# Decoder layer on eight cores: last unit's values mostly in column groups, tile A's tail stages moved, bias rows early, first queries without tile B's

## The chip, the cores and the metric

The kernel runs on all 8 NeuronCores of one Trainium2 chip (two dies of four cores). The metric is device time in microseconds, that of the slowest core. Each core has TensorE (PE), VectorE (DVE), ScalarE (ACT), GpSimd (POOL) and SyncE (SP); each engine runs its own queue in order, and semaphores tie the queues together.

## The reference

One pre-norm decoder layer over x (4 batches, 512 rows, width 128), in fp32:

```python
x = x + attn(layernorm(x))              # 16 heads of width 8, causal
x = x + xattn(ctx, ctx, layernorm(x))   # one head, 77 context rows
x = x + ffn(layernorm(x))

# attn: scores = relu(q @ k.T) * R_hat, with R_hat = (1 + exp(v)) / (1 + exp(v - w * distance)) per head,
#       causal mask, softmax(scores / sqrt(8)), @ val, @ Wo + bo
# ffn:  flat = its input; xn = its layernorm * ln_scale + ln_bias; xa = xn @ attn_w.T + attn_b + flat
#       h = gelu(xa @ w1[e] + b1[e]);  eo = h @ w2[e] + b2[e];  out = gelu(eo @ next_w.T + next_b)
#       expert e is fixed by the 128-row block
```

## The kernel before, in words

**Tiling.** Two cores share a batch. Each owns two blocks of 128 rows, tile A and tile B, and computes attention for them over the four blocks of its batch, which lie in slots; a slot X holds the block that serves A's or B's queries, by core kind. Heads go in four groups of four (R = 4 heads at once, in 32-row groups of TensorE's array; G = 4 groups). A unit is one head group of one tile pair: units 0 to 3 ("ax") handle X's and A's blocks, units 4 to 7 handle B's; `LAST` is 7.

**First stage.** Rows, projections and small constants come by DMA. DVE takes row statistics, POOL the power -0.5, DVE the norms (`first_norm`, L642), TensorE turns them (`turn_rows`, L908), ACT copies `normT` (L445). DVE also makes two scaled copies of Wq (`wq_x`, L660), ahead of `first_norm(0)`. TensorE then projects keys and queries (L1161 to L1169): three query blocks land in one PSUM bank, the last pair of products (L1168) is tile B's, and one DVE instruction (L668) masks all 384 columns into `q_m[:, 0]` for unit 0. ACT copies the same 384 columns into `q_all` (L459), from which POOL masks units 1 to 3 (`mask_q`, L332). ACT's queue starts with `head_c`, `strip_e` (L432, the gate strip that SP writes to DRAM and loads back in shifted windows, L263 to L275), three gates (L439), and then the `normT` copy.

**The units.** For unit u: `scores` (L964) on TensorE; `gates` (L673) on DVE multiplies by the gate and takes each row's maximum; `shifts` (L729) on DVE clips and subtracts; `turn_unit` (L988) transposes on TensorE and adds the causal mask; `prob` (L492) is ACT's exponential; `values` (L1056) multiplies with v, four heads in four column groups of the array, 24 instructions of 128 columns for a B unit; ACT copies (`o_copy`), TensorE turns back (`turn_context`), ACT saves (`ctx_save`). In TensorE's queue (L1172) scores(u+1) and values(u-1) stand ahead of unit u's turns; scores(u+1) also waits for gates(u), since they share PSUM banks 0 to 3. Side products fill in, among them `wo_keys` (L1051) at the end of unit 5, whose copy `wo_key_copy` (L569) is last in ACT's queue of unit 5.

**Tile A's tail** is placed by `A_AT` (L227): `context_turn` at the start of unit 6 (it waits for `wo_key`), `attn_out` and `xscore` between unit 6's turns.

**The last unit** goes head by head: `turn_last(r)` (L1012) turns three blocks of head r, `last_prob(r)` (L501) is its exponential, and `last_values(r)` (L1031) multiplies with the exponentials as the stationary operand and v as the moving one, 9 columns in each of six instructions per head (fp32 products are issued as pairs). `last_x` (L1024) adds X's part through the identity. The sums stand in PSUM row by row, so that DVE's `context_sum` (L801) divides them straight away.

**The tail**, for A (t = 0) and B (t = 1): `context_turn`, `attn_out`, `xscore`, softmax (`xmax` on DVE, `xprob` on ACT, `xprob_turn` on TensorE), `xout`, residual and statistics on DVE, rstd on POOL, `fnorm` and `flat` (for A on POOL, L399 and L403, for B on DVE), `fnorm_turn`, `fnorm_copy`, `xattn`, `xattn_copy`, `up` (four chunks), gelu (`hidden`), `next_bias` (a two-row product that carries biases, L1141), `next_product`, gelu (`act`), `y`, and the store. `keep_warm` (L903) issues products whose result is not used. The end of TensorE's queue is written out by hand from L1201:

```python
values(LAST - 1); turn_last(0); turn_context(LAST - 1); turn_last(1); last_values(0)
turn_last(2); turn_last(3); last_values(1); last_values(2); last_x(); last_values(3)
```

Of the kernel before, what the change touches and what calls it, by code (L numbers as in the profile page):

```python
# [12 lines left out]
P = 128  # L13
# [26 lines left out]
def decoder_program(nc, rows, proj, small_in, side_in, row_in, w1_in, w2T_in, out, CL, H):  # L40
# [32 lines left out]
    WARM = {"start": 10, "turn": 1}  # L73

    with ExitStack() as ctx:
# [3 lines left out]
        def sem(name):  # L79
# [139 lines left out]
        NORM_BANK, K_BANK, Q_BANK, V_BANK, SIDE_BANK, CONTEXT_BANK = (4, 5), (6, 4), 7, 6, 7, 7  # L219
        SIDE_COLS = {"xkey": slice(0, CL), "xkey_b": slice(CL, 2 * CL), "out_b": slice(2 * CL, 2 * CL + D),  # L220
# [6 lines left out]
        A_AT = {"context": (5, "early"), "context_sum": (5, "late"), "context_turn": (6, "start"),  # L227
                "context_copy": (6, "start"), "attn_out": (6, "early"), "xscore": (6, "mid")}

        def a_tail(u, place):  # L230
# [3 lines left out]
                  "fnorm_turn": 4, "xattn": 6, "next": 4}  # L234
        W2N_UNITS = (2, 3)

        def tail_out(name, t):
            if t == 1:
                return bank[:, B_BANK[name], :]
            if name == "xscore":  # L240
                return bank[:, TAIL_BANK, P:2 * P]
            return bank[:, TAIL_BANK, :]

        LAST = UNITS - 1

# [35 lines left out]
        def _(pool):  # L283
# [96 lines left out]
            def stage(name, t):  # L380
# [18 lines left out]
                elif name == "fnorm":  # L399
                    pool.wait_ge(done["xout_rstd"][t], 1)  # L400
                    pool.tensor_scalar(fnorm[:, t, :], res2[:, t, :], t_mv[:, t, 1, 0:1], t_rstd[:, t, 1, 1:2],
                                       ALU.subtract, ALU.mult).then_inc(done[name][t], 1)
                elif name == "flat":  # L403
                    pool.tensor_scalar(flat[:, t, :], res2[:, t, :], t_mv[:, t, 1, 0:1], t_rstd[:, t, 1, 0:1],
                                       ALU.subtract, ALU.mult).then_inc(done[name][t], 1)

# [6 lines left out]
            stage("fnorm", 0)  # L413
            stage("flat", 0)
# [3 lines left out]
        def _(act):  # L418
# [3 lines left out]
            def load_table(func):  # L422
# [9 lines left out]
            nc.scalar.activation(strip_e[:, :], dist, ACT.Sigmoid, bias=neg_v[:, H:H + 1],  # L432
                                 scale=small[:, SM_SW:SM_SW + 1]).then_inc(strip_ready, 1)
# [11 lines left out]
            nc.scalar.copy(normT[:, 0:2 * P], bank[:, NORM_BANK[0], 0:2 * P]).then_inc(normT_act, 1)  # L445
            make_gate(0, 3)
# [11 lines left out]
            act.wait_ge(q_first, 1)  # L458
            nc.scalar.copy(q_all[:, :], bank[:, Q_BANK, 0:3 * P]).then_inc(q_copied, 1)  # L459
# [54 lines left out]

            def ctx_save(u):
# [10 lines left out]
            def stage(name, t):  # L526
                if name in ("context_copy", "fnorm_copy"):
# [14 lines left out]
                elif name == "hidden":  # L542

                    for c in range(FC):
                        act.wait_ge(done["up"][t], c + 1)
                        nc.scalar.activation(hid[:, t, c * P:(c + 1) * P], bank[:, c, 0:P], ACT.Gelu,  # L546
# [31 lines left out]
            for u in range(LAST):  # L578
                for name in a_tail(u, "start"):
                    stage(name, 0)  # L580
                if u >= 1:
                    o_copy(u - 1)
                prob(u, 0)
# [17 lines left out]
                if u == G + 1:  # L601
                    wo_key_copy()
# [21 lines left out]
        def _(dve):  # L624
# [17 lines left out]
            def first_norm(f):  # L642
                dve.wait_ge(ln_rstd, f + 1)
                for q in (2 * f, 2 * f + 1):
# [12 lines left out]
                              ALU.mult, ALU.mult).then_inc(mask_ready, 1)  # L657
            dve.wait_ge(ld_proj, 16)
# [3 lines left out]
            first_norm(0)  # L662
# [129 lines left out]
            def stage(name, t):  # L792
# [93 lines left out]
            stage("xprob_copy", 1)  # L886
            stage("xout_add", 1)
# [11 lines left out]
        def _(pe):  # L899
# [124 lines left out]
            def last_x():  # L1024

                pe.wait_ge(x_scaled, 1)
                mm(bank[:, 0, 0:(R - 1) * 32].rearrange("p (r w) -> p r w", w=32)[:, :, 0:VW], ident[:, :],
                   part_x[:, 1, 0:R - 1, G - 1, :], start=False, stop=False)
                mm(last_sum(R - 1), ident[:, :], part_x[:, 1, R - 1, G - 1, :], start=False, stop=False)

            def last_values(r):  # L1031

                pe.wait_ge(exped, first_turn(LAST) + r + 1)
# [279 lines left out]
```

## Time and profile before

| | us |
|---|---|
| median of 3 runs | 69.67 (69.48 to 71.72) |
| the profiled execution | 69.83 |
| its span on the slowest core (core 3) | 68.1 |
| spans of the 8 cores | 66.1 to 68.1 |
| busy on core 3: PE / DVE / ACT / POOL | 58.1 / 40.9 / 35.6 / 18.9 |

The profile shows one execution. Busy times are of one engine, and TensorE's include the `keep_warm` products and pipelined overlaps, so they don't say what bounds the end. The chain of waits does: it is followed back from the last instruction, at each step to what released it. Granted clock 1.00 is 2.4 GHz, 0.50 is 1.2 GHz.

### The profile page before, as it was taken

How to read it: one execution, taken by the hardware profiler on the slowest of the kernel's cores; microseconds unless marked ns; L12 is line 12 of the kernel's file. 1: busy time of each engine (PE TensorE's matmuls, PEld its weight loads, DVE VectorE, ACT ScalarE, POOL GpSimd, SP SyncE). 2: the span in 40 equal slices, each digit the busy share in tenths (PEclk: the TensorE clock that was granted, in tenths of full speed). 3: DMA queues.
4: the chain of work that ended last, by engine and by line, in shares of the span. 5: the costliest groups of instructions: out<-in, count | busy, mean ns of one | idle time of the engine just before them, and what ended most of it. 6: DMA issues, size and time to landing. Idle time of an engine off the chain costs nothing.

```text
span 67.8 us, 1546 instructions; the slowest of 8 cores (66.1 to 68.1 us)
## 1 busy us (share of the span) xinstructions
PE 58.6 (86%) x552; PEld 47.7 (70%) x552; DVE 41.7 (62%) x178; ACT 35.7 (53%) x93; POOL 19.3 (28%) x44
## 2 busy tenths in 40 slices
PE   0996697588799999999999699999999999699940
PEld 0995584486575795868757369489988989488930
DVE  0068423999999495999999979616053554442030
ACT  0807987999363484664837514785032082160810
POOL 6719031970870028200550000130003057400000
PEclk9999999999999999999999999999985556999998
DMA  0699840989955998864000000000000000000011
GB/s 0 202 161 249 247 175 3 153 118 129 122 71 114 326 198 137 170 186 156 5 0 0 10 0 0 0 0 0 10 0 0 0 0 5 0 0 0 0 39 39
DMA packets 6347, 5.13 MB, mean 76 GB/s; under 512 B 450, under 2 KB 5954, under 8 KB 6340
## 3 DMA queue, kind: packets, MB, share of 16 engines
q1 hardware_dynamic: 6052, 4.83, 33.8%
q10 hardware_dynamic: 288, 0.21, 1.1%
q8 instruction: 4, 0.07, 0.4%
q14 instruction: 3, 0.02, 0.1%
HBM read 4.85 MB, written 0.19 MB: 74 GB/s over the span
## 4 chain that ended last, share of the span: by engine, by line
PE 69%; DVE 9%; ACT 7%; DMA 6%; issue 4%; ACTq 1%; DVEq 0%
PE bank L1003 11%; PE bank L906 7%; DMA small<-in_small 6%; PE bank L984 5%; DVE zbuf L692 5%; PE bank L1036 4%; PE bank L1069 3%; PE bank L979 3%; PE bank L1138 3%; PE bank L1151 3%; PE bank L1075 3%; ACT probT L498 3%; PE bank L960 3%; PE bank L1019 2%; ACT gate L439 2%
## 5 line engine op out<-in xcount | busy, mean ns | idle before, releaser
L906 PE MATMUL bank<-ident 128*128 128x128 f32 x56 | 12.1, 373 | 1.7 <-POOL ident L289 1.7
L906 PEld LDWEIGHTS bank<-ident 128*128 128x128 f32 x56 | 11.1, 286 | 1.8 <-POOL ident L289 1.7
L498 ACT ACTIVATE probT<-bank 128x512 f32<-128x512 f32 x17 | 10.0, 596 | 3.2 <-PE bank L1003 2.0
L1003 PE MATMUL bank<-ident,zbuf 128*128 128x128 f32 x68 | 9.9, 279 | 0.5 <-DVE zbuf L736 0.2
L1003 PEld LDWEIGHTS bank<-ident,zbuf 128*128 128x128 f32 x68 | 7.4, 141 | 2.4 <-issue 1.8
L704 DVE CUSTOM_DVE_ANT_0 zbuf<-bank,gate,m_xb 128x384 f32<-128x384 f32 x12 | 6.7, 613 | 0.8 <-PE bank L984 0.7
L692 DVE CUSTOM_DVE_ANT_0 zbuf<-bank,gate 128x128 f32<-128x128 f32 x28 | 6.2, 282 | 0.9 <-PE bank L979 0.9
L736 DVE SCALAR_TENSOR_TENSOR zbuf<-zbuf,m_ax 128x512 f32<-128x512 f32 x8 | 6.5, 851 | 0.1
L439 ACT ACTIVATE gate<-range_ax,neg_v,small 128x256 f32<-128x256 f32 x12 | 6.3, 594 | 0.0
L513 ACT COPY o_sb<-bank 128x256 f32<-128x256 f32 (+1 forms) x7 | 2.3, 328 | 6.3 <-PE bank L1069 3.4
L741 DVE TENSOR_SCALAR zbuf<-zbuf,m_b 128x384 f32<-128x384 f32 x12 | 4.8, 464 | 0.1
L424 ACT ACT_TABLE_LOAD x3 | 3.8, 1283 | 1.7 <-PEq L1300 1.7
L979 PE MATMUL bank<-kT,q_m 32*128 32x128 f32 x64 | 2.9, 294 | 1.8 <-DVE m_ax L692 1.3
L546 ACT ACTIVATE hid<-bank,side 128x128 f32<-128x128 f32 x8 | 2.3, 366 | 3.7 <-PE bank L1138 3.7
L979 PEld LDWEIGHTS bank<-kT,q_m 32*128 32x128 f32 x64 | 2.2, 185 | 2.5 <-issue 1.4
L984 PE MATMUL bank<-kT,q_m 32*128 32x384 f32 x32 | 3.7, 533 | 0.0
L393 POOL TENSOR_TENSOR t_rstd<-t_rstd,mhalf 128x1 f32<-128x1 f32 x2 | 1.1, 570 | 8.4 <-DVE t_rstd L776 8.4
L1036 PE MATMUL bank<-v_all,probT 128*128 128x9 f32 x24 | 3.1, 257 | 0.0
L1036 PEld LDWEIGHTS bank<-v_all,probT 128*128 128x128 f32 x24 | 2.9, 192 | 0.3 <-ACT probT L505 0.2
L1075 PEld LDWEIGHTS bank<-probT,v_all 128*9 128x9 f32 x72 | 1.6, 90 | 1.8 <-issue 1.1
L1075 PE MATMUL bank<-probT,v_all 128*9 128x128 f32 x72 | 2.7, 274 | 0.1
L360 POOL TENSOR_SCALAR m_xb<-m_ax,small 128x16 f32<-128x16 f32 x1 | 1.3, 1296 | 5.2 <-DVE m_ax L692 5.2
(187 smaller groups left out, 119.3 us busy)
## 6 DMA issues: line engine op xcount, KB each, us to landing
gate<-strip_scratch SPq DMA_DIRECT2D x8, 256.0 KB, 9.4
w2T<-in_w2T SPq DMA_DIRECT2D x1, 512.0 KB, 7.5
gate_near<-strip_scratch SPq DMA_DIRECT2D x1, 512.0 KB, 6.3
w<-in_w SPq DMA_DIRECT2D x1, 512.0 KB, 9.0
side<-in_side SPq DMA_DIRECT2D x1, 448.0 KB, 7.2
wproj<-in_proj SPq DMA_DIRECT2D x1, 192.0 KB, 4.0
side<-in_side SPq DMA_DIRECT2D x1, 174.0 KB, 4.6
res<-in_rows ACTq DMA_DIRECT2D x1, 128.0 KB, 3.3
```

Source lines behind the costliest of these rows:

```text
L439: nc.scalar.activation(gate[:, u, r, 0:2 * P], range_ax[:, :], ACT.Sigmoid, bias=neg_v[:, g:g + 1], scale=small[:, SM_W + g:SM_W + g + 1]) ...
L498: nc.scalar.activation(probT[:, u % 2, k * 512:(k + 1) * 512], bank_of_turn(n), ACT.Exp).then_inc(exped, 1)
L692: last = dve.tensor_tensor_reduce(zbuf[:, u % ZBUFS, z:z + P], bank[:, r, k * P:(k + 1) * P], weight[:, ::-1], 1.0, 0.0, ALU.mult, ALU.max ...
L704: last = dve.tensor_tensor_reduce(zbuf[:, u % ZBUFS, r * 3 * P:(r + 1) * 3 * P], bank[:, r, 0:3 * P], gate[:, i, r, P:4 * P][:, ::-1], 1.0 ...
L736: dve.scalar_tensor_tensor(out=z, in0=z, scalar=0.0, in1=top, op0=ALU.max, op1=ALU.subtract).then_inc(shifted, 1)
L741: dve.tensor_scalar(z, z, 0.0, m_b[:, r, u - G:u - G + 1], ALU.max, ALU.subtract).then_inc(shifted, 1)
L906: mm(bank[:, b, 0:P], ident[:, :], ident[:, :], start=True, stop=True)
L979: last = mm(bank[:, r, k * P:(k + 1) * P], q_m[rows_of[r], i, k * P:(k + 1) * P], kT[rows_of[r], k * P:(k + 1) * P], start=True, stop=True)
L984: last = mm(bank[:, r, 0:3 * P], q_m[rows_of[r], i, 2 * P:3 * P], kT[rows_of[r], P:4 * P], start=True, stop=True)
L1003: last = mm(bank_of_turn(n)[:, r * P:(r + 1) * P], zbuf[:, u % ZBUFS, at:at + P], ident[:, :], start=(r == 0), stop=(r == R - 1 and not di ...
L1036: last = mm(last_sum(r), probT[:, LAST % 2, at:at + P], v_all[:, k + 1, G * r + G - 1, :], start=(k == 0 and r == 0), stop=(k == 2 and r = ...
L1075: last = mm(bank[32 * r:32 * r + VW, O_BANK, 0:P], v_all[:, k + 1, G * r + i, :], probT[:, u % 2, k * 512 + r * P:k * 512 + (r + 1) * P], ...
```

## The change

1. *First stage.* `strip_e` moves in ACT's queue from before the first three gates to behind the `normT` copy. On DVE `first_norm(0)` runs before Wq's scaled copies. The fourth query product (tile B's) gets a bank of its own; DVE masks X's and A's 256 columns of unit 0 as soon as the first three products are done (`qa_psum`), and B's 128 in a second instruction; ACT's copy is in two pieces as well. Three more `keep_warm` products.
2. *Unit 5 and 6.* `wo_keys` and its copy move ahead of the third turn of unit 5. `context_turn(0)` moves from the start of unit 6 to behind scores(7) and values(5), `attn_out(0)` and `xscore(0)` to the end of unit 6.
3. *Last unit.* turn_last(0) stands ahead of values(6), turn_last(1) ahead of turn_context(6). Heads 0 to 2 are multiplied together in three column groups (`first_values`, 18 instructions of 128 columns), copied by ACT and turned by one instruction (`turn_first`) into the rows of head 3's sums, which keep the old form. `last_x` goes; `context_sum` adds X's part on DVE.
4. *Tail.* `xprob_turn(0)` moves ahead of `attn_out(1)`; xmax(0) ahead of context_sum(1); `fnorm(0)` and `flat(0)` from POOL to DVE; both bias rows (`next_bias`) into the waits for the softmaxes; the `up` chunks use other banks, so that B's last needs no wait; fillers change place and number.

The diff, cut to its core (PSUM bank tables, wait counts and line markers left out):

```diff
-A_AT = {"context": (5, "early"), "context_sum": (5, "late"), "context_turn": (6, "start"),
-        "context_copy": (6, "start"), "attn_out": (6, "early"), "xscore": (6, "mid")}
+A_AT = {"context": (5, "early"), "context_sum": (5, "late"), "context_turn": (6, "early"),
+        "context_copy": (6, "early"), "attn_out": (6, "end"), "xscore": (6, "end")}
...
-    stage("fnorm", 0)
-    stage("flat", 0)
...
-    nc.scalar.activation(strip_e[:, :], dist, ACT.Sigmoid, bias=neg_v[:, H:H + 1],
-                         scale=small[:, SM_SW:SM_SW + 1]).then_inc(strip_ready, 1)
...
     nc.scalar.copy(normT[:, 0:2 * P], bank[:, NORM_BANK[0], 0:2 * P]).then_inc(normT_act, 1)
+    nc.scalar.activation(strip_e[:, :], dist, ACT.Sigmoid, bias=neg_v[:, H:H + 1],
+                         scale=small[:, SM_SW:SM_SW + 1]).then_inc(strip_ready, 1)
...
-    act.wait_ge(q_first, 1)
-    nc.scalar.copy(q_all[:, :], bank[:, Q_BANK, 0:3 * P]).then_inc(q_copied, 1)
+    act.wait_ge(q_first, 2)
+    nc.scalar.copy(q_all[:, 0:2 * P], bank[:, Q_BANK, 0:2 * P]).then_inc(q_copied, 1)
+    nc.scalar.copy(q_all[:, 2 * P:3 * P], bank[:, QB_BANK, 0:P]).then_inc(q_copied, 1)
...
-        for name in a_tail(u, "start"):
-            stage(name, 0)
         if u >= 1:
             o_copy(u - 1)
+        for name in a_tail(u, "early"):
+            stage(name, 0)
...
             ctx_save(u - 1)
+        if u == G + 1:
+            wo_key_copy()
...
     stage("res1_copy", 0)
+    last_prob(0)
     o_copy(LAST - 1)
-    last_prob(0)
+    last_prob(1)
     ctx_save(LAST - 1)
-    last_prob(1)
     factors("b")
     last_prob(2)
     last_prob(3)
+    last_o_copy()
+    stage("xprob", 0)
     stage("context_copy", 1)
-    stage("xprob", 0)
...
+    first_norm(0)
     dve.wait_ge(ld_proj, 16)
     for k, f in enumerate((flag_a, flag_b)):
         last = dve.tensor_scalar(wq_x[:, k, :], wproj[:, 0:D], f, None, ALU.mult)
     last.then_inc(wq_ready, 1)
-    first_norm(0)
...
+    dve.wait_ge(qa_psum, 1)
+    dve.tensor_scalar(q_m[:, 0, 0:2 * P], bank[:, Q_BANK, 0:2 * P], mask_c[:, 0:1], None, ALU.mult
+                      ).then_inc(q_first, 1)
     dve.wait_ge(q_psum, 1)
-    dve.tensor_scalar(q_m[:, 0, :], bank[:, Q_BANK, 0:3 * P], mask_c[:, 0:1], None, ALU.mult
+    dve.tensor_scalar(q_m[:, 0, 2 * P:3 * P], bank[:, QB_BANK, 0:P], mask_c[:, 0:1], None, ALU.mult
                       ).then_inc(q_first, 1)
...
-            dve.wait_ge(pv_done, UNITS)
-            got = bank[:, 0, 0:P].rearrange("p (r g w) -> p r g w", g=1, w=32)
-            divide(1, slice(G - 1, G), got).then_inc(done[name][t], 1)
+            dve.wait_ge(o_turned, UNITS)
+            last = slice(G - 1, G)
+            got = bank[:, 0, 0:P].rearrange("p (r g w) -> p r g w", g=1, w=32)[:, :, :, 0:VW]
+            link(dve.tensor_tensor(ctx_all[:, 1, :, last, :], got, part_x[:, 1, :, last, :], ALU.add))
+            divide(1, last, ctx_all[:, 1, :, last, :]).then_inc(done[name][t], 1)
...
+    stage("xmax", 0)
     stage("context_sum", 1)
-    stage("xmax", 0)
...
+    stage("fnorm", 0)
+    stage("flat", 0)
...
-    def last_x():
...
-    def last_values(r):
-        pe.wait_ge(exped, first_turn(LAST) + r + 1)
+    def first_values():
+        pe.wait_ge(exped, first_turn(LAST) + R - 1)
+        pe.wait_ge(o_copied, LAST)
+        for k in range(3):
+            for r in range(R - 1):
+                at = r * 3 * P + k * P
+                last = mm(bank[32 * r:32 * r + VW, O_BANK, 0:P], v_all[:, k + 1, G * r + G - 1, :],
+                          probT[:, LAST % 2, at:at + P], start=(k == 0), stop=(k == 2))
+        last.then_inc(pv_done, 1)
+    def last_values():
+        r = R - 1
+        pe.wait_ge(exped, first_turn(LAST) + R)
         for k in range(3):
             at = r * 3 * P + k * P
-            last = mm(last_sum(r), probT[:, LAST % 2, at:at + P], v_all[:, k + 1, G * r + G - 1, :],
-                      start=(k == 0 and r == 0), stop=(k == 2 and r == R - 1))
-        if r == R - 1:
-            last.then_inc(pv_done, 1)
+            mm(last_sum(r), probT[:, LAST % 2, at:at + P], v_all[:, k + 1, G * r + G - 1, :],
+               start=(k == 0), stop=False)
+    def turn_first():
+        pe.wait_ge(o_copied, UNITS)
+        rows = (R - 1) * 32
+        mm(bank[:, 0, 0:rows], o_sb[0:rows, LAST % 2, 0:P], ident[0:rows, 0:rows], start=False, stop=True,
+           is_transpose=True).then_inc(o_turned, 1)
...
     def next_bias(t):
         if t == 0:
-            pe.wait_ge(done["xattn_copy"][t], 1)
+            pe.wait_ge(done["context_sum"][1], 1)
+        else:
+            pe.wait_ge(done["xmax"][t], 1)
         mm(tail_out("next", t)[:, 0:D], tile_sel[:, t * P:(t + 1) * P], out_b[:, :], start=True, stop=False)
...
-    mm(bank[:, Q_BANK, 2 * P:3 * P], wproj[:, 0:D], blocks(SLOT_B), start=True, stop=True).then_inc(q_psum, 1)
+    mm(bank[:, Q_BANK, 0:P], wq_x[:, 1, :], blocks(SLOT_B), start=False, stop=True).then_inc(qa_psum, 1)
+    mm(bank[:, QB_BANK, 0:P], wproj[:, 0:D], blocks(SLOT_B), start=True, stop=True).then_inc(q_psum, 1)
...
         turn_unit(u, 1)
         if u >= 1:
             turn_context(u - 1)
+        if u == G + 1:
+            wo_keys()
...
+        for name in a_tail(u, "end"):
+            stage(name, 0)
+    turn_last(0)
     values(LAST - 1)
-    turn_last(0)
+    turn_last(1)
     turn_context(LAST - 1)
-    turn_last(1)
-    last_values(0)
     turn_last(2)
     turn_last(3)
-    last_values(1)
-    last_values(2)
-    last_x()
-    last_values(3)
-    keep_warm(3, 2)
+    first_values()
+    last_values()
+    turn_first()
+    keep_warm(3, 3)
     stage("context_turn", 1)
+    stage("xprob_turn", 0)
     keep_warm(3, 1)
     stage("attn_out", 1)
     stage("xscore", 1)
-    stage("xprob_turn", 0)
-    keep_warm(3, 1)
     stage("xout", 0)
+    next_bias(0)
     keep_warm(3, 5)
     stage("xprob_turn", 1)
+    next_bias(1)
+    stage("xout", 1)
+    stage("fnorm_turn", 0)
+    keep_warm(3, 2)
+    stage("xattn", 0)
     keep_warm(3, 1)
-    stage("xout", 1)
-    keep_warm(3, 3)
-    stage("fnorm_turn", 0)
-    keep_warm(3, 1)
-    stage("xattn", 0)
-    up(0, (0, 1))
+    up(0, (0, 1, 2))
     stage("fnorm_turn", 1)
-    up(0, (2, 3))
-    next_bias(0)
+    up(0, (3,))
     stage("xattn", 1)
-    next_bias(1)
     next_product(0, (0, 1))
     up(1, (0, 1, 2, 3))
     next_product(0, (2, 3))
-    keep_warm(5, 1)
     next_product(1, (0, 1, 2, 3))
```

## Rows read from the trace of the kernel before

**Rows 1.** All cores: span and mean granted clock.

```profile
core 0: 67.4 us, clock 1.000
...
core 3: 68.1 us, clock 0.950
...
core 5: 66.5 us, clock 1.000
```

**Rows 2.** The page of core 3: granted TensorE clock in 40 slices, tenths.

```profile
PEclk9999975799999999999999999999975799999999
```

**Rows 3.** Chain of waits, core 3, first stage: start us, us, what.

```profile
6.29 0.48 ACT strip_e L432
6.77 1.48 ACT gate L439 x3
```

**Rows 4.** Timeline, core 3, first stage: start us, us, engine, line, operation, count, idle before.

```profile
7.69 0.44 PE L911 MATMUL bank<-ident,norm 128*128 128x128 f32 x2 [1.50 <-DVE norm L645]
...
11.53 0.62 DVE L668 TENSOR_SCALAR q_m<-bank,mask_c 128x384 f32<-128x384 f32 x1 [1.39 <-PE bank L1168]
...
12.29 0.92 PE L979 MATMUL bank<-kT,q_m 32*128 32x128 f32 x16
```

**Rows 5.** Timeline, core 5, the same stretch.

```profile
7.68 0.44 PE L911 MATMUL bank<-ident,norm 128*128 128x128 f32 x2 [1.35 <-DVE norm L645]
...
11.67 0.73 PE L979 MATMUL bank<-kT,q_m 32*128 32x128 f32 x16 [0.45 <-DVE q_m L668]
...
13.57 1.14 POOL L336 TENSOR_SCALAR q_m<-q_all,mask_c 128x384 f32<-128x384 f32 x2
...
14.26 2.02 DVE L736 SCALAR_TENSOR_TENSOR zbuf<-zbuf,m_ax 128x512 f32<-128x512 f32 x2
```

**Rows 6.** Chain of waits, core 3, unit 6.

```profile
39.25 0.33 PE bank L1097
39.58 0.86 PE bank L984 x8
40.44 0.77 PE bank L1075 x24
```

**Rows 7.** Timeline, core 3, DVE: the last reduction of gates(6).

```profile
38.08 0.61 DVE L704 CUSTOM_DVE_ANT_0 zbuf<-bank,gate,m_xb 128x384 f32<-128x384 f32 x1
```

**Rows 8.** Chain of waits, core 3, last unit.

```profile
44.99 0.48 PE bank L1019 x3
...
46.10 0.84 PE bank L1036 x6
...
47.76 1.29 PE bank L1036 x12
...
49.50 0.67 PE bank L1036 x6
```

**Rows 9.** Timeline, core 5, the tail.

```profile
49.67 0.18 DVE L757 RECIPROCAL ctx_rec<-bank 128x4 f32<-128x4 f32 x1 [2.23 <-PE bank L1036]
...
52.70 0.35 DVE L829 SCALAR_TENSOR_TENSOR res<-bank,xrec,res 128x128 f32<-128x128 f32 x1 [0.65 <-PE bank L1115]
...
53.30 0.28 DVE L813 SCALAR_TENSOR_TENSOR xlogit<-bank,t_rstd,xkey 128x77 f32<-128x77 f32 x1
...
55.08 0.79 POOL L401 TENSOR_SCALAR fnorm<-res,t_mv,t_rstd 128x128 f32<-128x128 f32 x1
...
60.38 0.35 DVE L851 TENSOR_SCALAR xat<-bank,attn_c 128x128 f32<-128x128 f32 x1 [1.21 <-PE bank L1126]
...
63.89 0.28 ACT L550 ACTIVATE act_out<-bank 128x128 f32<-128x128 f32 x1 [0.84 <-PE bank L1151]
```

**Rows 10.** Chain of waits, core 3, the tail.

```profile
61.98 0.41 PE bank L1145 x2
...
64.37 0.22 PE bank L906 x2
```

**Rows 11.** The page of core 1: granted TensorE clock in 40 slices, tenths.

```profile
PEclk9999999999999999999999999999655589999999
```

More of the change, by code:

```diff
@@ L71, in decoder_program @@
     ACT_UNITS = 3
-    WARM = {"start": 10, "turn": 1}
+    WARM = {"start": 10, "turn": 2}
     with ExitStack() as ctx:
@@ L233, in decoder_program @@
         B_BANK = {"context_turn": 4, "attn_out": 5, "xscore": 6, "xprob_turn": 4, "xout": 5,
-                  "fnorm_turn": 4, "xattn": 6, "next": 4}
+                  "fnorm_turn": 4, "xattn": 5, "next": 6}
         W2N_UNITS = (2, 3)
@@ L241, in tail_out @@
                 return bank[:, TAIL_BANK, P:2 * P]
+            if name == "next":
+                return bank[:, 0, :]
             return bank[:, TAIL_BANK, :]
         LAST = UNITS - 1
+        UP_BANK = ((1, 2, 3, TAIL_BANK), (1, 2, 3, 4))
         def last_sum(r):
@@ L398, in stage @@
                                        ).then_inc(done[name][t], 1)
[L399 to L405, printed above, removed]
             merge_ax()
@@ L513, in o_copy, with last_o_copy @@
                 nc.scalar.copy(o_sb[:, u % 2, 0:w], bank[:, O_BANK, 0:w]).then_inc(o_copied, 1)
+            def last_o_copy():
+                act.wait_ge(pv_done, UNITS)
+                nc.scalar.copy(o_sb[0:(R - 1) * 32, LAST % 2, 0:P], bank[0:(R - 1) * 32, O_BANK, 0:P]
+                               ).then_inc(o_copied, 1)
             def ctx_save(u):
@@ L526, in stage @@
             def stage(name, t):
-                if name in ("context_copy", "fnorm_copy"):
+                if name == "context_copy" or (name == "fnorm_copy" and t == 0):
                     dst = {"context_copy": cnormT, "fnorm_copy": fnormT}[name]
@@ L545, in stage @@
                         act.wait_ge(done["up"][t], c + 1)
-                        nc.scalar.activation(hid[:, t, c * P:(c + 1) * P], bank[:, c, 0:P], ACT.Gelu,
+                        nc.scalar.activation(hid[:, t, c * P:(c + 1) * P], bank[:, UP_BANK[t][c], 0:P], ACT.Gelu,
                                              bias=col[f"b1{TILES[t]}{c}"]).then_inc(done[name][t], 1)
@@ L1135, in up @@
                 for c in chunks:
-                    if t == 1:
+                    if t == 1 and c < FC - 1:
                         pe.wait_ge(done["hidden"][0], c + 1)
-                    mm(bank[:, c, 0:P], w1[:, t * FF + c * P:t * FF + (c + 1) * P], xat[:, t, :],
+                    mm(bank[:, UP_BANK[t][c], 0:P], w1[:, t * FF + c * P:t * FF + (c + 1) * P], xat[:, t, :],
                        start=True, stop=True).then_inc(done["up"][t], 1)
@@ L1166, in _ @@
             pe.wait_ge(normT_dve, 1)
-            mm(bank[:, Q_BANK, 0:P], wq_x[:, 1, :], blocks(SLOT_B), start=False, stop=True)
-            mm(bank[:, Q_BANK, 2 * P:3 * P], wproj[:, 0:D], blocks(SLOT_B), start=True, stop=True).then_inc(q_psum, 1)
+            mm(bank[:, Q_BANK, 0:P], wq_x[:, 1, :], blocks(SLOT_B), start=False, stop=True).then_inc(qa_psum, 1)
+            mm(bank[:, QB_BANK, 0:P], wproj[:, 0:D], blocks(SLOT_B), start=True, stop=True).then_inc(q_psum, 1)
             project_k(1)
@@ L1171, in _ @@
             project_values()
+            pe.wait_ge(q_copied, 2)
+            keep_warm(5, 1)
             for u in range(LAST):
-                for name in a_tail(u, "start"):
-                    stage(name, 0)
                 scores(u + 1)
@@ L1178, in _ @@
                 if u == 0:
[L1179 removed]
+                    keep_warm(5, 3)
                 for name in a_tail(u, "early"):
@@ L1182, in _ @@
                 turn_unit(u, 0)
-                for name in a_tail(u, "mid"):
-                    stage(name, 0)
                 turn_unit(u, 1)
```

16 lines of the change are left out of this document (4 added, 12 removed).

## The prediction

> **What bounds the kernel now.** I read the cores first, then the chain of waits of the slowest core, then timelines, stage by stage. The slowest core, core 3, spans 68.1 us and the profiled execution took 69.83: 1.73 us lie outside the span. Core 0 is at 67.4, core 5 at 66.5 with its clock never lowered [rows 1]. The granted clock of core 3 is full (2.4 GHz) but for two dips that reach half (1.2 GHz), one in slices 6 to 8 of forty, 1.7 us each, one in slices 30 to 32 [rows 2].
>
> The chain shows three stages. First, ACT's queue and then the projections set the pace: `strip_e` and three gates stand one behind the other until 8.25, and the copy of `normT` behind them [rows 3], and unit 0's queries until scores(0) at 12.29 [rows 4]. Then, up to the end of the last unit, the chain is nearly all TensorE. From 50.2 on it is a ladder of short instructions over four engines, where the order within each queue decides.
>
> **The change, part by part.** I work in the times of core 3, with core 5 as the same program at full clock.
>
> *ACT's first queue.* `strip_e` moves behind the `normT` copy. The gates start at 6.29 and end at 7.77; `first_norm(0)` now runs ahead of Wq's scaled copies, so turn_rows(0), 0.44 from 7.69, moves up by at least one DVE pass over 128 columns (0.35 for such a pass, L829 in [rows 9]) and is done by then too. The copy starts at 7.77, not 8.25: -0.48 [rows 3, 4]. The scaled copies run under `project_k(0)`. The strip's DMA, and with it the near loads and eight gate loads behind it in SP's queue, is released about 1.8 us later. I cost that at nothing: unit 3 is the first reader of the near gates, and its gates wait for TensorE; uncovered, it would cost those 1.8 us.
>
> *First queries.* `q_m` for unit 0 no longer waits for the fourth product (a pair of 128-column instructions, 0.22 [rows 10]) and covers 256 columns instead of 384: of its 0.62 us [rows 4] I take off 0.13 (a third, less a fixed part). -0.35 for scores(0). The bounds are 0, if DVE is held up, and -0.43 (0.22 and a full third). The second piece fits in the time in which DVE waits for scores(0), 0.73 [rows 5]. TensorE's two new waits cost nothing: the one for Wq's copies ahead of turn_rows(1) ends under project_k(0), and behind the one for ACT's two copies stands scores(1), which waits for gates(0) anyway.
>
> Together -0.83. But ACT has to copy the queries in two pieces, after the later piece: I put its gain, and that of POOL's `mask_q` behind it, at half: -0.44. DVE's shifts(0) took 2.02 us for its two instructions on core 5, starting while POOL's mask_q(2) and (3) were still running [rows 5]. The Trainium skill, "SBUF — State Buffer", section "Who interferes with whom", says that a VectorE instruction with two SBUF inputs and a GpSimd one that reads SBUF exclude each other for a whole instruction; the overlap on core 5 agrees. By that rule the sum would be -0.44 here; it is a rival below.
>
> The early dip cost core 3 0.62: its turn_rows(0) starts level with core 5's, its scores(0) at 12.29 against 11.67 [rows 4, 5]. TensorE had been idle ahead of those turns. The idle time shrinks by 0.39 and one product more keeps TensorE at work, but I leave the dip in: bounds 0 to -0.62, taken 0.
>
> *wo_key and A's tail stages.* Before, context_turn(0) at 39.25 waits for `wo_key` at the head of unit 6, and scores(7) behind it starts at 39.58 [rows 6]. Now `wo_keys` sits in front of turn_unit(5,2), its copy in front of prob(5,2), and scores(7) is first in unit 6. It then waits only for gates(6), whose last reduction runs from 38.08 to 38.69 [rows 7]: start 38.75, -0.83. On ACT, prob(6,0) now queues behind context_copy(0), but its own turn stands behind context_turn(0) on TensorE as well. Bounds: -0.33 (that turn's own piece) to -0.83.
>
> *The last unit.* From scores(7) to the first turn_last, 44.99, there are 5.41 us. values(6), 0.77 like L1075 in [rows 6], moves behind it; context_turn(0) comes in, a wait for wo_key's side goes out, the rest stays: 4.64. From there to the end of L1036 at 50.17 are 5.18 us: 2.80 in 24 L1036 instructions that stream 9 columns each (0.84, 1.29, 0.67), 0.45 in last_x (49.50 less the end of the piece before), and 1.93 in turns [rows 8]. Now: turns 1.93, values(6) 0.77, first_values 0.65, last_values 0.67, turn_first 0.30 until DVE sees it, and 0.30 of waiting for the exponentials, since L1036 no longer stands between the turns. That is 4.62. first_values has 18 instructions in three column groups: bounds 0.58 (18 of 24 parts of 0.77) and 0.77; taken 0.65. The wait lies between 0 and 0.84, the cover that is gone. In all 9.26 instead of 10.59: -1.33. ACT's `last_o_copy` runs under last_values. early_context and xmax(0) finish before turn_first.
>
> *The tail.* On core 5 context_sum(1) starts at 49.67 and act(1) at 63.89: 14.22 us [rows 9]. The new add in context_sum costs 0.22 (like a small DVE instruction), xmax(0) has left its way, and three fillers instead of two are hidden behind them: 0. Four savings remain.
> 1. xlogit(1) at 53.30 stands on DVE behind xout_add(0), 52.70, which waits for xout(0); TensorE issued xout(0) only after xscore(1), xprob_turn(0) and a filler. With xprob_turn(0) early, the add and the stats, 0.60 from one to the other, run while POOL works out rstd(1), and xmax(1) waits for that alone: -0.58.
> 2. fnorm(0) on POOL takes 0.79, and flat(0) follows it; on DVE a pass over the same tile took 0.35 (L829), and both fit into DVE's wait for xout(1). 0.44, and DVE is free when the rstd comes: -0.6 on xat(0).
> 3. From xlogit(1) to xat(1), 60.38, are 7.08 us. Beside saving 2, next_bias(0), 0.41 [rows 10], no longer stands in front of xattn(1), and fnorm(1) no longer waits for xat(0): -0.6.
> 4. From xat(1) to act(1): next_bias(1), 0.41, and the filler, 0.22, are gone [rows 10]: -0.63.
> Sum -2.4. Bounds: -1.0 (savings 4 and one bias row alone, where the others meet the next queue) to -2.6. The bias rows stand where TensorE waits for a softmax anyway, and what they wait for is done by then; uncovered, each costs its 0.41.
>
> *The late dip.* Core 3 ends 1.6 us behind core 5 [rows 1]; 0.62 is the early dip, so the late one cost 1.0. On core 3 the clock fell right after the L1036 stretch, on core 1 within it, and there for four slices [rows 2, 11]. Those instructions stream 9 columns each and mostly give way to 128-column ones. I take -1.0; bounds 0 and -1.0.
>
> Core 3: 68.1 - 0.83 - 0.83 - 1.33 - 2.4 - 1.0 = 61.7. Core 0, which had no late dip [rows 1], becomes the slowest: 67.4 - 0.83 - 0.83 - 1.33 - 2.4 = 62.0. With 1.73 outside, 63.7. The median of the runs shown (69.67) lies 0.16 below the profiled one, so **63.6 us**, faster by 8 to 9%.
>
> **Rivals.**
> *A late dip stays.* The new tail has fewer fillers and still 9-column products. Against it: they last 0.67 instead of 2.80 us. A core like 3 keeps its 1.0 us (64.4 with the 1.73); a dip as long as core 1's, twice core 3's, on core 0 costs 2.0 (65.7).
> *POOL holds DVE in shifts(0)*: the 2.02 us of that pair began while mask_q's 1.14 from 13.57 were running [rows 5]; if it ends only when POOL lets go, and POOL moves up by 0.44 alone, the other 0.39 is given back: 64.0.
> *The tail meets another queue*: savings 1 to 3 end in the next wait on POOL or ACT (the table load before fnorm_copy(0) leaves under 0.1 us in my sum). Then 1.8 comes back: 65.4. If the last unit's exponentials also cost the full 0.84: 65.9.
> *The change does little:* if last_values and turn_first were bound by ACT's exponentials all along, last unit and tail start no earlier; the first stage, wo_key and saving 4 leave 69.67 - 2.3 = 67.4, and if TensorE's lead melts before unit 6 as well, 68.5 or more.
> *Slower:* the low clock does not end after the first stage. In the TensorE-bound units each us of work at 2.4 GHz becomes two. To eat the whole gain of 6 us it must last 12 us on end through units 1 to 7; 17 us of it, through the units up to the fifth, give 63.6 + 8.5 = 72.1. Against it: the longest dip in these traces is core 1's of about four slices, 7 us, and the first stage now idles less.
>
> **How the numbers follow.** Forecast 0.50, its own range 62.9 to 64.3, POOL's rival within it or just beside it 0.15 (64.0); no dip on any core 0.08 (62.2 to 62.9, core 5's 66.5 less 5.4, plus 1.73); late dip 0.14; tail or exponentials 0.07; little change 0.03; slower 0.03. The range 62.2 to 65.8 leaves out the last three in part, under 2 in 10. Two per cent, about what a measurement can tell here, is 68.3 to 71.1: faster 0.94, same 0.03, slower 0.03.
>
> **What would show it.** In the new profile: the normT copy 0.4 to 0.5 us earlier after `small` lands; scores(0) with a two-piece q_m; shifts(0) no longer than 2.0; no TensorE wait for `wo_key` and scores(7) right behind gates(6); 18 column-group products in about 0.65, six 9-column ones in 0.67, and context_sum(1) 9.3 us after scores(7); xlogit(1) no longer behind xout_add(0); context_sum(1) to act(1) in 11.8; clock 1.00 from 48 on. I am wrong if TensorE waits more than 0.84 us for the last exponentials, if a dip runs into the tail on a late core, or if fnorm_copy(0) waits for the table load.

## The result and the profile after

The changed kernel takes 63.35 us (median of 4 runs, 63.07 to 63.62) where the kernel before, beside it on the same chip, takes 69.96 (69.48 to 71.72): a ratio of 0.908, with a 95% interval of 0.899 to 0.916. The forecast was 63.6. The profiled execution took 63.07, its slowest core, core 6, spans 61.3, and 1.77 lie outside. The cores of the kernel after [rows 1]:

```profile
core 0: 60.3 us, clock 1.000
...
core 3: 60.3 us, clock 1.000
...
core 5: 59.7 us, clock 1.000
core 6: 61.3 us, clock 1.000
```

No core's clock is below 0.997: both dips of core 3 [rows 2] and the long one of core 1 [rows 11] are gone. The timeline of the kernel after, core 6 (start us, us, engine, line, operation, count, idle before):

```profile
10.10 0.48 DVE L673 TENSOR_SCALAR q_m<-bank,mask_c 128x256 f32<-128x256 f32 x1 [0.66 <-PE bank L1191]
10.51 0.34 DVE L676 TENSOR_SCALAR q_m<-bank,mask_c 128x128 f32<-128x128 f32 x1
...
10.73 0.73 PE L991 MATMUL bank<-kT,q_m 32*128 32x128 f32 x16
...
12.94 2.09 POOL L343 TENSOR_SCALAR q_m<-q_all,mask_c 128x384 f32<-128x384 f32 x2
...
13.33 1.33 DVE L744 SCALAR_TENSOR_TENSOR zbuf<-zbuf,m_ax 128x512 f32<-128x512 f32 x2
...
37.04 0.93 PE L996 MATMUL bank<-kT,q_m 32*128 32x384 f32 x8 [0.20 <-DVE m_b L712]
...
46.47 0.20 DVE L813 TENSOR_TENSOR ctx_all<-bank,part_x 128x36 f32<-128x36 f32 x1 [0.47 <-PE bank L1060]
...
49.75 0.30 DVE L823 SCALAR_TENSOR_TENSOR xlogit<-bank,t_rstd,xkey 128x77 f32<-128x77 f32 x1
...
55.78 0.35 DVE L861 TENSOR_SCALAR xat<-bank,attn_c 128x128 f32<-128x128 f32 x1 [0.58 <-PE bank L1148]
...
58.74 0.28 ACT L554 ACTIVATE act_out<-bank 128x128 f32<-128x128 f32 x1 [0.62 <-PE bank L1175]
```

These rows answer to [rows 4, 5, 9]. `q_m` comes in two pieces and scores(0) starts behind the first. The pair shifts(0) on DVE took 1.33 us where it had taken 2.02, and now POOL's two `mask_q` are the ones that are held, 2.09 instead of 1.14 [rows 5]. scores(7) (37.04) waits 0.20 for DVE, not for `wo_key` [rows 6]. From there the chain of waits of the same core (start us, us, what) goes on like this [rows 8, 10]:

```profile
36.45 0.53 DVE zbuf L712
37.04 0.93 PE bank L996 x8
37.97 0.77 PE bank L1097 x24
...
41.85 0.33 PE bank L1031 x3
42.23 0.77 PE bank L1097 x24
...
44.72 0.81 PE bank L1043 x18
45.53 0.77 PE bank L1053 x6
46.30 0.14 PE bank L1060
...
51.25 0.41 PE bank L1169 x2
51.66 0.46 PE bank L1137 x2
52.12 0.11 PE bank L1140
52.23 0.45 PE bank L918 x4
```

The 24 products of 9 columns, 2.80 us before, are six now (L1053), and 18 column-group products stand ahead of them (L1043).

I cut each core's timeline at the same instructions and compare the slowest core of each kernel. Start to start, in us:

| stretch | before, core 3 | after, core 6 | forecast for the difference |
|---|---|---|---|
| start to `head_c` (when `small` lands) | 6.08 | 5.87 | 0 |
| `head_c` to scores(0) | 6.21 | 4.86 | -0.83 |
| scores(0) to scores(7) | 27.22 | 26.31 | -0.83 |
| scores(7) to context_sum(1) | 10.70 | 9.43 | -1.33 |
| context_sum(1) to xlogit(1) | 4.73 | 3.28 | -0.58, and the late dip -1.0 |
| xlogit(1) to xat(1) | 7.08 | 6.03 | -1.2 |
| xat(1) to act(1) | 3.51 | 2.96 | -0.63 |

The differences add up to -6.79; the profiled executions differ by 6.76 (69.83 less 63.07). From scores(7) on, these stretches repeat within 0.02 us on cores without a dip, so the experiments are read by stretches. `head_c` to scores(0) is longer on cores where `small` lands early, so it is read where `small` lands late. Medians, uncertain by about 0.6 us, carry only the larger effects. The changed kernel ran once more beside some of the experiments: 63.51, ratio 0.907. I take 63.43, the mean of its two medians, as the base of the "+" below.

### The profile page after: what moved, and what is told of

Same layout as the page of the kernel before. It is cut to its first block, busy times and chain, and to the rows that moved or that the text cites. A ratio compares the mean times of both kernels' runs of the same rounds, so it can differ in the third digit from the quotient of the medians.

```text
span 61.3 us, 1547 instructions; the slowest of 8 cores (59.7 to 61.3 us)
## 1 busy us (share of the span) xinstructions
PE 54.0 (88%) x549; PEld 43.2 (70%) x549; DVE 41.3 (67%) x182; ACT 35.9 (59%) x95; POOL 18.0 (29%) x42
## 4 chain that ended last, share of the span: by engine, by line
PE 56%; DVE 25%; DMA 8%; issue 3%; ACT 3%; POOL 1%; ACTq 1%; DVEq 0%
DVE zbuf L712 11%; DMA small<-in_small 8%; PE bank L1015 7%; DVE zbuf L749 6%; PE bank L918 5%; PE bank L991 5%; PE bank L996 4%; PE bank L1160 4%; PE bank L1175 3%; DVE zbuf L700 3%; PE bank L1031 3%; PE bank L1097 3%; PE bank L1091 2%; PE bank L930 2%; PE bank L972 1%
## 5 line engine op out<-in xcount | busy, mean ns | idle before, releaser
L918 PE MATMUL bank<-ident 128*128 128x128 f32 x56 | 10.0, 330 | 1.7 <-POOL ident L296 1.7
L918 PEld LDWEIGHTS bank<-ident 128*128 128x128 f32 x56 | 8.9, 240 | 1.9 <-POOL ident L296 1.7
L744 DVE SCALAR_TENSOR_TENSOR zbuf<-zbuf,m_ax 128x512 f32<-128x512 f32 x8 | 5.2, 692 | 0.1
L996 PE MATMUL bank<-kT,q_m 32*128 32x384 f32 x32 | 4.2, 533 | 0.2 <-DVE m_b L712 0.2
L343 POOL TENSOR_SCALAR q_m<-q_all,mask_c 128x384 f32<-128x384 f32 x3 | 2.7, 902 | 2.0 <-ACT q_all L457 2.0
L641 DVE BATCH_NORM_STATS2 stats<-res 128x6 f32<-128x128 f32 x4 | 0.9, 278 | 2.7 <-DMA res<-in_rows 2.7
L1019 PE MATMUL bank<-causal_b,ident_b 128*128 128x512 bf16 x7 | 2.7, 379 | 0.0
L700 DVE DVE_READ_ACCUMULATOR2_ANT m_ax<- 128x1 f32 x32 | 2.6, 83 | 0.0
L1160 PE MATMUL bank<-xat,w 128*128 128x128 f32 x16 | 2.4, 284 | 0.3 <-issue 0.3
```

Of the source, the lines that this page charges most:

```text
L700: last = dve.tensor_tensor_reduce(zbuf[:, u % ZBUFS, z:z + P], bank[:, r, k * P:(k + 1) * P], weight[:, ::-1], 1.0, 0.0, ALU.mult, ALU.max ...
L744: dve.scalar_tensor_tensor(out=z, in0=z, scalar=0.0, in1=top, op0=ALU.max, op1=ALU.subtract).then_inc(shifted, 1)
L918: mm(bank[:, b, 0:P], ident[:, :], ident[:, :], start=True, stop=True)
L996: last = mm(bank[:, r, 0:3 * P], q_m[rows_of[r], i, 2 * P:3 * P], kT[rows_of[r], P:4 * P], start=True, stop=True)
L1160: mm(bank[:, UP_BANK[t][c], 0:P], w1[:, t * FF + c * P:t * FF + (c + 1) * P], xat[:, t, :], start=True, stop=True).then_inc(done["up"][t], 1)
```

## The experiments

**The whole first stage undone.**

```diff
+strip_e = Sigmoid(dist)          # ScalarE, ahead of the first three gates
 gates(0, 0..2); normT copy
-strip_e = Sigmoid(dist)
...
+wq_x copies                      # VectorE
 first_norm(0)
-wq_x copies
...
-q_m[:, 0] in 256 + 128 columns, q_all in two copies, two banks
+q_m[:, 0] in 384 columns, q_all in one copy, one bank
```

> The first stage as it was before the change: strip_e ahead of the first gates, Wq's scaled copies ahead of the first norm, unit 0's queries in one bank, one q_m and one copy; the rest of the changed kernel stays, its fillers too. By the sum of the prediction the time rises from 63.35 by 0.83 us to 64.2. If the early clock dip left because TensorE idles less in this stage, it comes back here on the cores with a late small: their granted clock reads about 0.97 and the time is 64.8. If the two more fillers in this stage removed it, every core stays at 1.00 and 64.2 holds. Rival: the 0.83 us melts before unit 6 because TensorE or VectorE has slack on the way: 63.4 to 63.6.

64.77, ratio 0.930 (0.921 to 0.940): +1.3, more than the 0.83. The clock stays at 1.00 on all cores. Two stretches moved: `head_c` to scores(0) is 5.61 on the late cores instead of 4.86 (+0.75), and scores(1) to scores(2) is 3.74 on all eight instead of 3.06 (+0.68). The second part I had not forecast. The next two runs part the halves.

**Its halves.** First `strip_e` and the scaled copies alone:

> Half of the first stage undone: strip_e ahead of the first gates again and Wq's scaled copies ahead of first_norm(0); the queries stay split. The prediction puts 0.48 us on this half: head_c to scores(0) on a core with a late small rises from 4.86 to 5.34. The whole first stage undone cost 1.3 us, of which 0.75 lie ahead of scores(0) and 0.68 between scores(1) and scores(2), where shifts(0) took 2.02 us instead of 1.33 beside GpSimd's mask_q. If GpSimd and VectorE meet there because the queries reach q_all earlier against scores(0) when they are not split, this kernel keeps shifts(0) at 1.33, and the time is 63.9. If strip_e's place decides it, shifts(0) takes 2.02 here and the time is 64.6.

64.05, ratio 0.914. scores(1) to scores(2) stays at 3.06. On the core with the latest `small` (5.42) the way from `head_c` to scores(0) is 5.25: +0.39. Then the queries alone:

> The other half undone: unit 0's queries in one bank, with one q_m and one copy on ScalarE; strip_e and the scaled copies stay late. The prediction puts 0.35 us on it (0.27 left if the other half is worth its 0.48 of the measured 0.75). If the split also parts GpSimd's mask_q from VectorE's shifts(0), that pair takes 2.02 us here, scores(1) to scores(2) takes 3.74 instead of 3.06, and the time is 64.4; if it doesn't, 63.75.

63.68, ratio 0.908. `head_c` to scores(0) is 5.22 (+0.36), and scores(1) to scores(2) 3.74: it is the split of the queries that parts POOL from DVE. The timeline of this kernel, core 0:

```profile
13.01 1.15 POOL L343 TENSOR_SCALAR q_m<-q_all,mask_c 128x384 f32<-128x384 f32 x2
...
13.72 2.01 DVE L740 SCALAR_TENSOR_TENSOR zbuf<-zbuf,m_ax 128x512 f32<-128x512 f32 x2
```

Here POOL is in its second mask (from 13.58) when DVE comes (13.72), and DVE's pair takes 2.01; its second instruction, 1.11 us instead of 0.68, then overlaps the gate that POOL makes next. In the changed kernel DVE comes (13.33) while POOL is still in the first mask, is next, and POOL's second mask (from 13.50) is held. The Trainium skill, "SBUF — State Buffer", section "Who interferes with whom", says that whoever issues first gets the shared ports for a whole instruction and that the issue order decides who blocks; the two timelines agree, in both directions. The time rose by only 0.25 although the stretches rose by 1.04: a stall that five cores of the changed kernel have in unit 4 was on no core in this profile (last section).

**wo_key and A's tail stages back.**

```diff
-"context_turn": (6, "early"), "attn_out": (6, "end"), "xscore": (6, "end")
+"context_turn": (6, "start"), "attn_out": (6, "early"), "xscore": (6, "mid")
...
-wo_keys() and its copy ahead of turn_unit(5, 2) and prob(5, 2)
+wo_keys() and its copy at the end of unit 5
```

> wo_key and its copy at the end of unit 5 and A's tail stages at their places before the change. By the prediction +0.83 us, 64.2, with a TensorE wait for wo_key_ready at the head of unit 6. Rival: since VectorE's gates(6) release scores(7) on the profiled core, the wait for wo_key only takes the place of part of that wait, as in the kernel before: +0.3, 63.7. If VectorE alone sets the pace there: 63.4.

63.96, ratio 0.918: +0.5. The wait is back (timeline, core 6):

```profile
36.44 0.33 PE L1119 MATMUL bank<-ident,cnorm 128*128 128x128 f32 x1 [0.62 <-ACT wo_key L576]
```

scores(6) to scores(7) is 4.91 instead of 4.16 (+0.75), and scores(7) to the `cnorm` of tile B gets shorter by 0.27, since `context_turn(0)` no longer lies in it: +0.48. The first expectation was right on the wait and too high on the sum, as it left that transfer out.

**The last unit back.**

```diff
-turn_last(0); values(6); turn_last(1); turn_context(6); turn_last(2); turn_last(3)
-first_values(); last_values(); turn_first()
+values(6); turn_last(0); turn_context(6); turn_last(1); last_values(0); turn_last(2)
+turn_last(3); last_values(1); last_values(2); last_x(); last_values(3)
```

> The last unit as before the change: values as 9-column products of each head, the x part added by TensorE, context_sum(1) reading that sum from the bank. Tail, wo_key and first stage stay. By the sum of the prediction +1.33 us from scores(7) to context_sum(1), 64.7 without a dip. If the 9-column products are what the late clock dip comes from, several cores show a clock of 0.95 to 0.98 with low slices from the stretch of L1036 on, and the time is 65.7. If the dip came from the tail's idle time, or from both together, every core stays at 1.00. Rival by the profile of the changed kernel: scores(7) to context_sum(1) took 9.43 there, so only +1.16, 64.5.

69.38, ratio 0.986 (0.976 to 0.997): 5 to 6 us more, the largest effect by far, and no execution of it came under 68.19. The cores, the granted clock of the slowest core's page, and its sums by stretch (us, then busy time and count of PE, PEld, DVE, ACT, POOL, then clock, DMA share, GB/s):

```profile
core 0: 62.1 us, clock 1.000
...
core 6: 67.9 us, clock 0.898
```

```profile
PEclk9999999999999999999999999998555555559999
```

```profile
44.00:48.00 4.00, 4.00 (x35) 3.98 (x35) 1.57 (x6) 1.77 (x6) 0.00 (x0) 0.89 0.01 4
48.00:52.00 4.00, 4.00 (x21) 4.00 (x20) 0.74 (x4) 0.48 (x2) 0.00 (x0) 0.50 0.00 0
```

The same sums for core 6 of the changed kernel:

```profile
48.00:52.00 4.00, 3.78 (x27) 3.10 (x27) 2.96 (x14) 1.90 (x4) 1.26 (x2) 1.00 0.00 0
```

The clock falls in the slice from 45.8 us on, while the 9-column products stream (twelve from 45.33, six from 47.09), to half, 1.2 GHz, and stays there for eight slices of 1.7 us. TensorE was not idle before that: it is busy for all of 44 to 48 us. At half clock it gets fewer instructions done in four busy microseconds (21 instead of 27), and `xlogit(1)` to `xat(1)` takes 8.83 on this core instead of 6.03. Core 0, without a dip, shows the work alone: scores(7) to `cnorm` of tile B is 11.02 instead of 9.87, +1.15. The dip is longer than in the kernel before, which had the same products and the older tail; why is open.

**The last unit alone put on the kernel before** (first stage, wo_key, tail and fillers are the old ones):

> Of the change only the last unit: values of the first three heads in column groups, turned into the sum bank, six 9-column products, order of the turns; with the bank numbers that the changed kernel uses. First stage, wo_key, tail and fillers as before. If the 9-column products are what the late dip comes from, no core shows a low slice after 48 us, and the time falls by 1.33 (its work) and by the late dip: a ratio of about 0.965, some 67.3 to 67.8 us. If the old tail's gaps bring the dip as well, several cores stay below 0.98 and the ratio is 0.98. The early dip on the cores with a late small may stay.

67.63, ratio 0.966 (0.959 to 0.974): 2.4 us less, where 1.33 and 1.0 were forecast. No core has a low slice between 48 us and its last one, and the old tail takes 3.41, 7.08 and 3.51 from `cnorm` to act(1), as on the cores before that had no dip. So the old tail with its fillers doesn't bring the dip by itself; the old form of the last unit ahead of it does. Both runs exchange that form as a whole: the order of the turns and `last_x` go with the 9-column products. That the products are what counts is argued from where the clock falls, and no run changed their width alone.

**The tail's fillers out.**

```diff
 turn_first()
-keep_warm(3, 3)
 stage("context_turn", 1)
...
-keep_warm(3, 1), keep_warm(3, 5), keep_warm(3, 2), keep_warm(3, 1)
```

> The changed kernel without the twelve fillers of its tail (all that stand behind turn_first). If idle time of TensorE in the tail is enough to bring the late dip, some cores show a clock below 0.99 with low slices behind slice 31, and the time is 64.4 or more. If only the 9-column products bring it, the clock stays at 1.00, and the time is the same or up to 0.3 us less, as no filler stands in front of a product.

66.65, ratio 0.951 (0.941 to 0.960): about +3. All eight cores dip, to 0.896 to 0.947. The slowest core's page and its sums by stretch:

```profile
PEclk9999999999999999999999999999955555555899
```

```profile
44.00:48.00 4.00, 3.25 (x37) 2.42 (x37) 2.21 (x10) 2.27 (x8) 0.00 (x0) 0.97 0.00 0
48.00:52.00 4.00, 3.12 (x13) 2.59 (x12) 2.02 (x10) 1.12 (x5) 0.56 (x1) 0.50 0.02 4
```

The 9-column products are as few as in the changed kernel; what is different is that TensorE idles between the tail's short products (it is busy for 3.25 of the 4.00 us from 44 on, against 3.95 in the changed kernel), and the clock falls there. So two things bring the late dip here, each without the other, and the changed kernel avoids both: it streams few 9-column products, and its fillers cover the gaps.

**The fillers of the first stage and unit 0 out.**

```diff
-WARM["turn"] = 2;  keep_warm(5, 1) ahead of scores(1);  keep_warm(5, 3)
+WARM["turn"] = 1;                                       keep_warm(5, 2)
```

> Only the three fillers that the change adds in the first stage and unit 0 are taken out again (one behind the first turns, one ahead of scores(1), one behind it). If these fillers removed the early dip, the cores with a late small show a clock of 0.97 and the time is 64.0. If the order of the first stage removed it, the clock stays at 1.00 and the time is 63.2 to 63.5. The kernel with the old first stage and these fillers had no early dip, so I lean to the first.

63.66, ratio 0.910: +0.2. One core, the one with the latest `small` (`head_c` at 5.72), has the early dip: a clock of 0.972, and `head_c` to scores(0) in 6.03 instead of 4.86. Counted by the duration of the query products (0.63 instead of 0.39 for two), 5 of 24 cores ran them at half speed in the three profiles without these fillers (this one, the kernel before, the last unit alone), and 1 of 88 in the eleven with them. The order of the first stage does not decide: its old order with the fillers had no dip. The fillers make the early dip rarer; they don't rule it out, as the last kernel below shows.

**The tail back**, and of it fnorm(0) and flat(0) alone:

```diff
-xmax(0); context_sum(1)                    # VectorE
+context_sum(1); xmax(0)
...
-fnorm(0); flat(0)                          # VectorE
+fnorm(0); flat(0)                          # GpSimd, behind xout_rstd(0)
...
-xprob_turn(0) ahead of attn_out(1); next_bias(0), next_bias(1) under the softmaxes
+xprob_turn(0) behind xscore(1); next_bias(0), next_bias(1) around xattn(1)
```

> The tail as before the change: fnorm(0) and flat(0) on GpSimd, xmax(0) behind context_sum(1), xprob_turn(0) behind xscore(1), both bias rows late and the fillers in their old places. The sum of the prediction says +2.4 us, 65.75; the distances read from the two profiles (14.22 on one core before, 12.27 after) say +1.95, 65.3. Rival: the savings 1 to 3 do not add up because the chain meets POOL's power or the table load all the same: +1.0, 64.4. If the tail's idle time brings the late dip, some cores show a clock below 0.98 and the time is 66 or more.

65.76, ratio 0.944 (0.933 to 0.955): +2.3. On every core `cnorm` to `xlogit(1)` goes from 2.84 to 3.41, `xlogit(1)` to `xat(1)` from 6.03 to 7.08, and `xat(1)` to act(1) from 2.96 to 3.51: +2.17 in all, with the clock at 1.00.

> Only fnorm(0) and flat(0) back on GpSimd, behind the power of xout's spread. The prediction puts 0.6 us on this (xlogit(1) to xat(1) 6.63 instead of 6.03; 64.0 us). Rival: in the changed kernel fnorm_copy(0) starts 0.16 us behind the table load's probe, so the load hides part of fnorm(0) on GpSimd, and only flat(0) and the later power of tile 1 show: +0.3, 63.7.

63.95, ratio 0.911: +0.5, `xlogit(1)` to `xat(1)` 6.56. Timeline, core 4:

```profile
52.09 0.79 POOL L408 TENSOR_SCALAR fnorm<-res,t_mv,t_rstd 128x128 f32<-128x128 f32 x1
52.88 0.78 POOL L411 TENSOR_SCALAR flat<-res,t_mv,t_rstd 128x128 f32<-128x128 f32 x1
...
52.94 0.33 PE L1147 MATMUL bank<-ident,fnorm 128*128 128x128 f32 x1 [0.28 <-POOL fnorm L408]
```

The turn waits for POOL, not for ScalarE's table: the 0.6 of the forecast is 0.54, and the rival with the table load falls.

**A step further.** TensorE is idle for only 0.37 us from 13.44 to 37.04 in the changed kernel (core 6), while the tail streams twelve fillers. So work moves from the one to the other:

```diff
-w2n_products(0), w2n_products(1) and their copies in units 2 and 3
...
 turn_first()
-keep_warm(3, 3)
+w2n_products(0, (0, 1, 2))
...
-keep_warm(3, 1)
+w2n_products(0, (3,))
...
-keep_warm(3, 5); xprob_turn(1); next_bias(1)
+w2n_products(1, (0, 1, 2, 3)); next_bias(1); xprob_turn(1)
```

> The changed kernel with one step more: the sixteen products of next_w with W2 (0.99 us each eight) leave units 2 and 3, where TensorE has no idle time, and take the place of nine fillers of the tail, which are products of the same shape; they go to banks 2 and 3, and ScalarE copies them out in its gaps there; next_bias(1) goes ahead of xprob_turn(1). If TensorE is what bounds units 1 to 7, scores(4) and scores(5) come earlier by up to 1 and 1.5 us, and what VectorE and GpSimd (m_xb ahead of gates(4)) let through is about 1.0: 62.3 us, with the clock at 1.00 throughout. If VectorE bounds units 4 to 6 all along, the gain melts to 0.3: 63.1. If ScalarE's two copies push hidden(0) or res1_copy(1) back, the tail gives 0.5 us back: 62.8. If the gates' DMA is late in unit 4, no gain at all.

62.05, ratio 0.883 (0.875 to 0.891): faster than both. Seven cores span 59.1 to 59.7 us at a clock of 1.00 in the profile; core 2, at 62.4, had an early and a late dip, and its `xlogit(1)` to `xat(1)` took 7.12. A clock of 1.00 throughout, which was expected, it does not have: in four of its eight executions one core reads 0.969 to 0.971, where the eight executions of the changed kernel show nothing below 0.995, and its times go from 61.56 to 64.19. scores(0) to scores(7) is 25.13 to 25.19 on all cores, against 25.83 to 26.85 in the changed kernel, and on the seven cores the tail is unchanged: 2.84, 6.03, 2.96. What now bounds gates(4) is POOL, as expected (timeline, core 4):

```profile
24.34 0.62 DVE L712 CUSTOM_DVE_ANT_0 zbuf<-bank,gate,m_xb 128x384 f32<-128x384 f32 x1 [0.20 <-POOL m_xb L367]
...
47.19 1.16 PE L971 MATMUL bank<-side,w2T 128*128 128x128 f32 x8
```

## Why the prediction was right, and where it was not

The time was right, within 0.3 us, but several of its terms were off, and that they cancelled is luck.

*First stage, -0.83.* Measured -0.75: `strip_e` 0.39 (forecast 0.48), the query split 0.36 (0.35). This was the right mechanism, a little less of it. The forecast took the whole 0.48 of `strip_e`; in the timeline of the kernel before, core 3, the gates start 0.38 after it, before it ends:

```profile
6.29 0.48 ACT L432 ACTIVATE strip_e<-small,neg_v 128x112 f32<-128x112 f32 x1
6.67 1.57 ACT L439 ACTIVATE gate<-range_ax,neg_v,small 128x256 f32<-128x256 f32 x3
```

*Shifts(0), taken as unchanged.* This step failed: -0.68 on cores with a full clock. The prediction kept the 2.02 us of that pair, "no longer than 2.0", and had DVE held by POOL longer as its rival. It had the shift itself right: POOL moves up less than DVE. What it had wrong is what follows from that. On core 5 before, POOL's second mask starts at 14.12 and DVE at 14.26; on core 6 after, DVE starts at 13.33 and the second mask at 13.50. The order turned round, and POOL is the one that waits. I had looked at who starts first before the change and not at what the change does to that order.

*Early dip, taken as staying.* It went. It cost core 3 0.61; and core 0, whose granted clock reads 1.000 [rows 1], had lost 1.16 in the same place, as the duration of its products shows (below). So core 0 did not become the slowest; besides, `small` landed 0.8 us earlier on it than before, at 5.10.

*wo_key, -0.83.* scores(7) moved by 0.75 and waits only for gates(6), as forecast; with what `context_turn(0)` adds behind it, which the prediction counted in the last unit, 0.48.

*Last unit, -1.33.* Measured -1.27, and 9.43 where 9.26 was forecast for the new one. scores(7) to the first turn took 4.65 (forecast 4.64), and from there the turns, values(6) and the waits 3.00 (1.93 + 0.77 + 0.30, as forecast). The term that was mis-sized is `first_values`: 0.77 (44.69 to 45.46) instead of 0.65, the upper bound.

*Tail, -2.4.* Measured -1.95. The order of the softmaxes gave 0.57 and fnorm/flat(0) 0.54, but the new add in context_sum, priced at 0.22 and set off in full against xmax(0)'s leaving, lies on the path: from context_sum(1) to `xlogit(1)` 3.28 against 3.63, -0.35 and not -0.58. The savings on `xat(1)` gave 1.05 of 1.2, those behind it 0.55 of 0.63. The bias row of tile B that the chain lists (51.25) cost nothing, as supposed: with it ahead of xprob_turn(1), in the last kernel, the stretch is the same 6.03.

*Late dip, -1.0.* Right in place and size (1.10 on core 3: `cnorm` to `xlogit(1)` 4.51 against 3.41), and the cause that was named, the 9-column products, fits: two runs show that the dip comes and goes with the last unit's old form, which streams them. What was missed is how near the rival was: without the fillers the new tail dips on all cores.

*Cores apart in unit 4.* Not in the sum: a stall of 0.46 on core 6, up to 1.0 on others, which ate part of the 0.68.

Of the rivals, POOL holding DVE, the tail meeting another queue, little change and a lasting low clock fell. The late dip was absent from the changed kernel's profile. "No dip on any core", which got 0.08 and 62.2 to 62.9, is the one whose condition came true, though not at its time (63.07 in the profile): the 0.45 that the tail fell short by and the stall outweighed the 0.68 of shifts(0).

## What to carry to other kernels

Where the clock can fall, ask of each stretch of small products what it does to the clock as well as what it takes: here 1.15 us of work in the last unit, put back, cost 5 to 6. If a kernel streams fillers in a latency-bound stretch, look for real products of that shape in the stretch that TensorE bounds and move them there, and then read the clock of every core again: here it gained 1.4 us, and single cores dipped again. When an edit shifts one of two engines that exclude each other, work out the new order of their instructions, not only the new start.

## What the runs showed of the hardware

**The granted clock does not tell all.** Core 0 of the kernel before, timeline:

```profile
9.74 0.63 PE L911 MATMUL bank<-ident,norm 128*128 128x128 f32 x2
10.17 0.64 PE L1164 MATMUL bank<-normT,wproj 128*128 128x128 f32 x2
```

Such pairs take 0.38 to 0.39 at full clock; here, with the clock given as 1.00, they take 0.63, like those of core 3 in its dip. The trace of core 0 holds clock records only from 11.3 us on, that of core 3 from 5.9, so the 1.00 says nothing of this stretch. Durations are the safer sign.

**Column groups.** 18 products in three groups take 0.77 us, as long as 24 in four: both are six deep, and the fourth group beside the three costs nothing.

**A stall at one place of TensorE's program.** The changed kernel, second run, timeline of core 2:

```profile
23.37 0.91 PE L996 MATMUL bank<-kT,q_m 32*128 32x384 f32 x2
25.77 0.92 PE L996 MATMUL bank<-kT,q_m 32*128 32x384 f32 x6 [1.49 <-issue]
```

Nothing in the profile releases the third product of scores(4). In the kernel before and in the one without the three new fillers, which are six instructions, the stall lies six instructions later, at the first product of values(3). Counted from the start of TensorE's trace it is the 212th matmul in all of them. It was nil on three cores of the changed kernel's first profile and 0.5 to 1.0 us on the other five, and scores(0) to scores(7) came to 25.83 up to 28.24 over its two profiles. The start spread the cores as much: scores(0) lies between 9.51 and 10.73 in the first profile. The Trainium skill, "Runtime: NRT & Kernel Launch", section "Instruction fetch mechanics", says that the sequencer fetches its program in blocks of 256 instructions while it runs, and that crossing into the next is mostly hidden. A place that stays the same by the count of instructions agrees with that, the cost here does not. On some cores, and on all eight of the kernel with the queries in one bank, there is no stall at that product; no run took it apart, so the cause stays open.
